# Gated delta rule in a decoder kernel: a head's output work moved among the next head's inverse levels, and corrections written to upper bank halves

## The chip, the cores and the metric

The kernel is one program on one core of a Trainium2 chip. It runs twelve blocks of a small decoder one after the other. The metric is the device time of one execution in microseconds, as the median of several runs.

## What is computed

The change touches one of the twelve blocks, the gated delta rule. Cut to what matters, with 1024 tokens seen as 16 sequences of 64, width 128 and 8 heads:

```python
q = l2norm(silu(x @ Wq)); k = l2norm(silu(x @ Wk)); v = silu(x @ Wv)
beta = sigmoid(x @ Wb); g = -exp(A_log) * softplus(x @ Wa + dt_bias)
def step(S, inp):                      # over the 64 tokens of a sequence
    S = S * a_t                        # a_t = exp(g_t)
    delta = (v_t - k_t @ S) * beta_t
    S = S + outer(k_t, delta)
    return S, (q_t @ S) * DK ** -0.5
o = rms_norm(o) * o_norm_w * silu(x @ Wg)
x = x + o.reshape(b, s, H * DV) @ Wo
```

The kernel does not walk over the 64 tokens. It writes the recurrence of a sequence as a 64x64 triangular system and inverts it.

## The kernel before

All of it is in `delta_heads` (from L1700). The tokens lie in 8 tiles of 128, two sequences to a tile, and most steps are done in two halves `g` of four tiles. The heads follow each other in a Python loop that is unrolled into one instruction stream for each engine: PE (`tensor` block), ACT (`scalar`), POOL (`gpsimd`) and DVE (`vector`). The order on an engine is the order of the code, and semaphores named in `per` tie the engines together. PSUM has eight banks of 512 columns; `PS[:, b, :]` is bank b.

One head, by the names that the prediction uses:

- **projected, silued**: `project_tile` (L1821) makes a 128x512 product of q, k, v and gate for each of 8 tiles, in banks 6 and 7 in turn; ACT applies Silu (L1977). The next head's tiles are projected late in this head.
- **turned**: K and Q are transposed (L1864, L1869) and copied by ACT (L1993).
- **row weights**: squares of q and k (POOL L2046 for tiles 0 to 3, DVE L2093 for tiles 4 to 7), their sums (L2097, L2102), reciprocals, `weights` (L2106). POOL scales the decays with them (L2063).
- **gram, lower, level0**: K by K (L1857), times the decays (`lower`, L2125), then the first level of the inverse (L2130, L2131) and its transpose on PE (`other`, L1904). POOL masks `lower` for each level into `CC` (L2068).
- **levels 1 to 4**: PE makes y = CC X' (L1840), ACT copies it (L2003), PE makes the corrections of X' (`t_corrected`) and X (`x_corrected`), DVE subtracts them (L2146, L2152). Level 2 is followed by `pairs` of the next head (L1833), level 3 by its decays.
- **scale_values** (L2110, L2111): DVE scales v by row, 128x1024; before level 1.
- **z, w, v, mixed**: four groups of products after the inverse (L1848, L1840). DVE subtracts v from z (`delta`, L2156).
- **output**: statistics of the result (L2164 to L2172), a root on ACT (L2021), factors (L2176, L2177), then `normalise` (L2182, 8 instructions with the gate `GW` that POOL makes in `gates`, L2054), transposes on PE (`turn_out`, L1883), copies by ACT (L2026), `project_out` (L1890) and the addition to the residual (`add_out`, L2118). Normalising stands at the end of the head; turning and projecting stand in the next head around `other`.

Of the kernel before, what the change touches and what calls it, by code (L numbers as in the profile page):

```python
# [149 lines left out]
def decoder_kernel(nc, d, out, first=0, last=12):  # L150
# [19 lines left out]
    with ctx:  # L170
# [1539 lines left out]
        def delta_heads():  # L1710
# [21 lines left out]
            corner = lambda g, rows, t: PS[rows, g, (t % 4) * SEQ:(t % 4 + 1) * SEQ]  # L1732
            SIDES = [slice(b * SEQ, (b + 1) * SEQ) for b in range(PER)]
# [35 lines left out]
            def table_decays(dve, s):  # L1769
# [26 lines left out]
            per = dict(projected=8, silued=8, squared=1, inverted=1, weights=1, qk_rooted=1, scaled=1,  # L1796
# [4 lines left out]
                       ocopied=2, out=2, added=2)  # L1801
            gram_bank = lambda h: 4 if h == 0 else 6
            with phase(*per, "vec", "table_logits", "table_act", "table_vec") as (block, s):
# [10 lines left out]
                def _(pe):  # L1814
                    def project_tile(h, t):

                        if t >= 2:
                            waits(pe, h)("silued", t - 1)
                        elif h > 0:
                            waits(pe, h)("decayed", t + 1)  # L1820
                        pe.matmul(PS[:, 6 + t % 2, :], HT[:, t * P:(t + 1) * P], W4[:, bass.ts(h, HALF)],  # L1821
                                  start=True, stop=True).then_inc(s["projected"], 1)
# [13 lines left out]
                    def products(bank, left, right, g):  # L1836

                        for t in range(4 * g, 4 * g + 4):
                            for rows in SIDES:
                                mm = pe.matmul(corner(bank, rows, t), blocks(left)[rows, t, :], blocks(right)[rows, t, :],  # L1840
# [36 lines left out]
                    def turn_out(h):  # L1877
                        if h < H - 1:
                            waits(pe, h + 1)("tcopied", 2)
                        for g in range(2):  # L1880
                            waits(pe, h)("onormed", g + 1)
                            for t in range(4 * g, 4 * g + 4):
                                mm = pe.transpose(square(2 + g, t), OO[:, t, :], ident)  # L1883
# [10 lines left out]
                    def head(h, more):  # L1894
                        at = waits(pe, h)
                        if h > 0:
                            turn_out(h - 1)
                        else:
                            at("tcopied", 1)
# [7 lines left out]
                        if h > 0:  # L1907
                            project_out(h - 1)
                        at("decayed", 2)
                        at("tcopied", 2)  # L1910
                        at("lower", 2)
                        for g in range(2):
                            mm = feature_products(6 + g, KH, QH, g)
                        mm.then_inc(s["inner"], 1)
                        for l in range(1, LV):
                            at("masked", l)
                            for g in range(2):
# [5 lines left out]
                                products(g, CC[l], XXT, g).then_inc(s["ymade"], 1)  # L1923
                            for g in range(2):
# [3 lines left out]
                                elif h > 0:  # L1928
# [601 lines left out]
```

## Time and profile before

| | us |
|---|---|
| median of 3 runs | 1496.01 |
| lowest, highest | 1495.65, 1500.74 |
| profiled execution | 1499.28 |
| its span | 1497.4 |
| mean granted TensorE clock in it | 0.905 |

A page of the profile gives, for each engine, busy time and groups of instructions; the timeline lists instructions in order of time with the idle time before them and what ended it; the table of stretches gives busy time and granted clock between two moments. A granted clock of 1.00 is 2.4 GHz and 0.50 is 1.2 GHz. A PE matmul in fp32 shows as two records with a weight load each (PEld). The delta rule lies between about 980 and 1354 us of the span.

### The profile page before, as it was taken

How to read it: one execution, taken by the hardware profiler on the slowest of the kernel's cores; microseconds unless marked ns; L12 is line 12 of the kernel's file. 1: busy time of each engine (PE TensorE's matmuls, PEld its weight loads, DVE VectorE, ACT ScalarE, POOL GpSimd, SP SyncE). 2: the span in 40 equal slices, each digit the busy share in tenths (PEclk: the TensorE clock that was granted, in tenths of full speed). 3: DMA queues.
4: the chain of work that ended last, by engine and by line, in shares of the span. 5: the costliest groups of instructions: out<-in, count | busy, mean ns of one | idle time of the engine just before them, and what ended most of it. 6: DMA issues, size and time to landing. Idle time of an engine off the chain costs nothing. (4 is left out here: it accounts for less than half of the span.)

```text
span 1497.4 us, 32592 instructions
## 1 busy us (share of the span) xinstructions
PE 1155.6 (77%) x13668; PEld 776.8 (52%) x13668; DVE 784.7 (52%) x2080; ACT 549.3 (37%) x952; POOL 285.4 (19%) x270
## 2 busy tenths in 40 slices
PE   2788899888886777781958769578988888978851
PEld 2456444465564444561735428436766666765621
DVE  5756333475565442473137663445456545463757
ACT  3445322254352223350415302154344444423540
POOL 0220000022110000014212015422333422330200
PEclk8899999999999999995889899789888899989985
DMA  5300667100000000004110323300000000000000
GB/s 201 136 2 3 154 190 196 28 2 2 2 3 1 2 2 1 1 2 153 50 37 2 96 74 99 92 30 2 2 3 2 2 1 3 2 2 1 2 0 14
DMA packets 31266, 59.80 MB, mean 40 GB/s; under 512 B 4456, under 2 KB 19432, under 8 KB 30768
## 3 DMA queue, kind: packets, MB, share of 16 engines
q1 hardware_dynamic: 25872, 46.52, 10.8%
q10 hardware_dynamic: 2688, 6.70, 1.2%
q0 software_dynamic: 2560, 4.49, 1.0%
q8 instruction: 109, 1.79, 0.5%
q14 instruction: 37, 0.30, 0.1%
HBM read 52.42 MB, written 9.77 MB: 42 GB/s over the span
## 5 line engine op out<-in xcount | busy, mean ns | idle before, releaser
L293 PE MATMUL PS<-identb,onesb 128*128 128x512 bf16 x467 | 133.5, 429 | 94.1 <-PEq L166 44.3
L680 POOL TENSOR_TENSOR BIG<-KT,CS 128x512 f32<-128x512 f32 x64 | 64.4, 1038 | 494.3 <-SPq L166 466.5
L293 PEld LDWEIGHTS PS<-identb,onesb 128*128 128x128 bf16 x467 | 46.4, 108 | 156.1 <-issue 92.1
L774 DVE TENSOR_REDUCE BIG<-PS 128x16 f32<-128x1024 f32 x64 | 78.4, 1225 | 66.7 <-PE PS L721 65.0
L820 ACT ACTIVATE BIG<-BIG 128x1024 f32<-128x1024 f32 x64 | 67.6, 1057 | 71.9 <-DVE BIG L775 71.9
L747 PE MATMUL PS<-VD,BIG 128*64 128x18 f32 x2048 | 71.4, 212 | 12.9 <-ACT BIG L814 12.0
L1531 DVE TENSOR_TENSOR BIG<-BIG 128x1024 f32<-128x1024 f32 x32 | 39.2, 1225 | 79.1 <-ACT BIG L1523 66.6
L775 DVE TENSOR_TENSOR BIG<-PS,BIG 128x1024 f32<-128x1024 f32 x64 | 78.4, 1224 | 2.2
L747 PEld LDWEIGHTS PS<-VD,BIG 128*64 128x64 f32 x2048 | 66.7, 138 | 23.8 <-issue 20.0
L814 ACT ACTIVATE BIG<-PS 128x512 f32<-128x512 f32 x128 | 69.5, 594 | 19.6 <-PE PS L734 18.2
L734 PE MATMUL PS<-CS,BIG 128*128 128x128 f32 x512 | 68.1, 276 | 0.9 <-ACT BIG L820 0.9
L1821 PE MATMUL PS<-BIG,HT 128*128 128x512 f32 x128 | 63.4, 637 | 5.3 <-ACT BIG L1977 5.3
L1523 ACT ACTIVATE BIG<-PS 128x1024 f32<-128x1024 f32 x32 | 32.8, 1025 | 80.8 <-PE PS L1501 80.8
L1484 PE MATMUL PS<-BIG 128*128 128x512 f32 x128 | 60.4, 594 | 2.7 <-DVE BIG L1531 2.7
L1501 PE MATMUL PS<-HT,BIG 128*128 128x512 f32 x128 | 60.0, 592 | 0.0
L734 PEld LDWEIGHTS PS<-CS,BIG 128*128 128x128 f32 x512 | 56.5, 141 | 5.8 <-ACT BIG L820 4.2
L2003 ACT ACTIVATE EXTRA<-PS 128x256 f32<-128x256 f32 x64 | 24.6, 384 | 90.8 <-PE PS L1840 88.9
L1605 PE MATMUL PS<-WT,BIG 128*16 128x128 f32 x504 | 26.6, 284 | 35.6 <-DVE BIG L1651 34.9
L1977 ACT ACTIVATE BIG<-PS 128x512 f32<-128x512 f32 x64 | 38.1, 597 | 38.4 <-PE PS L1821 38.4
L1840 PE MATMUL PS<-BIG,EXTRA 64*64 64x64 f32 x1280 | 50.2, 222 | 2.4 <-DVE BIG L2146 2.4
L2146 DVE TENSOR_TENSOR BIG<-BIG,PS 128x256 f32<-128x256 f32 x64 | 26.8, 418 | 40.8 <-PE PS L1840 39.7
L721 PE MATMUL PS<-BIG,QT 32*64 32x256 f32 x1024 | 44.6, 399 | 4.0 <-DVE BIG L775 2.7
(446 smaller groups left out, 2465.3 us busy)
## 6 DMA issues: line engine op xcount, KB each, us to landing
BIG<-gates_dram SPq DMA_DIRECT2D x64, 256.0 KB, 4.2
BIG<-L2f_w_dram SPq DMA_DIRECT2D x48, 128.0 KB, 3.5
WT<-weights_dram ACTq DMA_DIRECT2D x1, 4685.5 KB
BIG<-L0f_w_dram SPq DMA_DIRECT2D x16, 256.0 KB, 3.3
BIG<-L1f_w_dram SPq DMA_DIRECT2D x16, 256.0 KB, 5.8
BIG<-L3a_w_dram SPq DMA_DIRECT2D x1, 2048.0 KB, 7.4
xs_dram<-slots_dram SPq DMA_DIRECT2D x1, 1300.0 KB, 12.4
EXTRA<-xs_dram SPq DMA_DIRECT2D x15, 81.2 KB, 2.1
```

The source lines that it names most:

```text
L293: pe.matmul(PS[:, bank, :].rearrange("p (r k) -> p r k", r=4), onesb[:, :], identb[:, :].unsqueeze(1).broadcast_to([P, 4, P]), start=True, ...
L680: pool.tensor_tensor(KM[t], KT[:, t * P:(t + 1) * P].unsqueeze(1).broadcast_to([P, GROUPS, P]), cst("gmask").unsqueeze(2).broadcast_to([P, ...
L734: mm = pe.transpose(PS[:, 4 + half, (j % 4) * P:(j % 4 + 1) * P], EX[t % 3][:, j * P:(j + 1) * P], ident)
L747: mm = pe.matmul(mixed[q, 2 * j:2 * j + 2, :], PT[t % 2][:, j, q], VD[:, PER * t + b, j, :, :], start=True, stop=True)
L774: c.step(dve.tensor_reduce(m, S, AX.X, ALU.max))
L775: dve.tensor_tensor(four(EX[t % 3]), S, m.unsqueeze(3).broadcast_to([P, 4, 4, SEQ]), ALU.subtract)\
L814: act.activation(PT[t % 2][:, 4 * half:4 * half + 4, :], PS[:, 4 + half, :].rearrange("p (j q) -> p j q", j=4), ACT.Copy)\
L820: act.activation(EX[t % 3], EX[t % 3], ACT.Exp).then_inc(s["exped"], 1)
L1484: pe.matmul(PS[:, 6 + h, :], W2[u][:, c * P:(c + 1) * P], HID[c % 2][:, h * HALF:(h + 1) * HALF], start=False, stop=False, skip_group_chec ...
L1501: mm = pe.matmul(PS[:, 2 * (c % 2) + h, :], W1[unit % 2][:, c * P:(c + 1) * P], HT[:, h * HALF:(h + 1) * HALF], start=True, stop=True)
L1821: pe.matmul(PS[:, 6 + t % 2, :], HT[:, t * P:(t + 1) * P], W4[:, bass.ts(h, HALF)], start=True, stop=True).then_inc(s["projected"], 1)
L1840: mm = pe.matmul(corner(bank, rows, t), blocks(left)[rows, t, :], blocks(right)[rows, t, :], start=True, stop=True)
```

## The change

The output work of head h leaves the end of head h and the start of head h+1 and is cut in pieces: statistics end and mean squares after level 1 of head h+1, factors and the first half of normalising after level 2, the second half after level 3, `turn_out` in level 4 between y and the corrections, `project_out` after w, `add_out` after level 4. The result stays in banks 4 and 5 until then, so the corrections `t_corrected`, which had those banks, go to columns 256 to 511 of banks 0 and 1. `scale_values` moves from before level 1 to before level 4. Both `lower` products now come ahead of all of level 0, and PE does `inner` ahead of `other`. The projections use banks 6, 7, 4, 5, 6, 7, 6, 7, all eight stand together ahead of v, and the transposes of the next head stand between v and mixed. All squares are made by POOL. ACT loads the root's table in level 1, Exp's in level 2 and Silu's in level 3.

```diff
@@ PE: project_tile, head
-                        if t >= 2:
-                            waits(pe, h)("silued", t - 1)
-                        elif h > 0:
+                        if t >= 4:
+                            waits(pe, h)("silued", t - 3 if t < 6 else t - 1)
+                        elif t >= 2 and h > 1:
+                            waits(pe, h - 2)("added", t - 1)
+                        elif t < 2 and h > 0:
                             waits(pe, h)("decayed", t + 1)
-                        pe.matmul(PS[:, 6 + t % 2, :], HT[:, t * P:(t + 1) * P], W4[:, bass.ts(h, HALF)],
+                        pe.matmul(PS[:, project_bank[t], :], HT[:, t * P:(t + 1) * P], W4[:, bass.ts(h, HALF)],
...
+                            if l == LV - 1 and h > 0:
+                                turn_out(h - 1)
                             for g in range(2):
                                 at("ycopied", 2 * (l - 1) + g + 1)
...
-                                products(4 + g, XX, YY, g).then_inc(s["t_corrected"], 1)
+                                products(upper_corner, g, XX, YY, g).then_inc(s["t_corrected"], 1)
...
+                        if h > 0:
+                            project_out(h - 1)
                         if more:
-                            for t in range(4):
+                            for t in range(TILES):
                                 project_tile(h + 1, t)
+                            waits(pe, h + 1)("silued", 4)
+                        if h > 0:
+                            waits(pe, h - 1)("added", 2)
                         for g in range(2):
                             at("zcopied", g + 1)
                             at("wcopied", g + 1)
                             wide_products(4 + g, WW, tiles(ZZ), g).then_inc(s["vmade"], 1)
                         if more:
-                            for t in range(4, TILES):
-                                project_tile(h + 1, t)
+                            turn(h + 1)
@@ ACT: head
+                            if l == 1:
+                                act.activation(small[:, 739:740], idle[:, :], ACT.Sqrt)
+                            elif l == 2:
+                                root_norms(h)
+                                if h > 0:
+                                    root_out(h - 1)
+                                if more:
+                                    act.activation(small[:, 741:742], idle[:, :], ACT.Exp)
+                            elif l == 3 and more:
                                 decays(h + 1)
+                                act.activation(idle[:, :], idle[:, :], ACT.Silu)
@@ POOL
+                    def squares(h):
+                        for n in range(2):
+                            waits(pool, h)("silued", 4 * n + 4)
+                            tiles_of = slice(4 * n, 4 * n + 4)
+                            pool.tensor_tensor(SQ2[:, tiles_of], SIL[:, tiles_of, 0:2, :], SIL[:, tiles_of, 0:2, :], ALU.mult)\
+                                .then_inc(s["squared"], 1)
@@ DVE: levels
                         for l in range(1, LV):
+                            if l == LV - 1:
+                                scale_values(h)
...
+                            if h > 0 and l == 1:
+                                mean_squares(h - 1)
+                            elif h > 0 and l == 2:
+                                out_factors(h - 1)
+                                normalize_out(h - 1, 0)
+                            elif h > 0 and l == 3:
+                                normalize_out(h - 1, 1)
+                        if h > 0:
+                            add_out(h - 1)
```

`gates` on POOL is unchanged: it waits for the second half of normalising of the head before (`onormed`, 2), since it overwrites `GW`.

DVE in a middle head, around the end of the levels. Before, levels 3 and 4 and what follows (L2146 and L2152 subtract corrections, L2156 is delta, L2097 sums squares, L2093 makes squares, L2164 statistics):

```order
L2146 TENSOR_TENSOR BIG2<-BIG2,PS 128x256
L2152 TENSOR_TENSOR BIG2<-BIG2,PS 128x256
L2146 TENSOR_TENSOR BIG2<-BIG2,PS 128x256 x2
L2156 TENSOR_TENSOR EXTRA<-EXTRA,PS 128x512 x2
L2097 TENSOR_REDUCE ROOM<-ROOM 128x8
L2093 TENSOR_TENSOR ROOM<-BIG0 128x1024
L2164 BN_STATS stats<-PS 128x6 x8
```

The same place now (L2172 and L2178 subtract, L2142 is half of normalising, L2115 and L2116 are `scale_values`, L2123 `add_out`, L2191 delta, L2106 sums squares):

```order
L2172 TENSOR_TENSOR BIG2<-BIG2,PS 128x256
L2178 TENSOR_TENSOR BIG2<-BIG2,PS 128x256
L2142 SCALAR_TENSOR_TENSOR XNR<-PS,ROOM,KT 128x128 x4
L2115 TENSOR_TENSOR ROOM<-ROOM 128x8
L2116 TENSOR_TENSOR BIG0<-BIG0,ROOM 128x8x128
L2172 TENSOR_TENSOR BIG2<-BIG2,PS 128x256 x2
L2123 TENSOR_TENSOR XR<-XR,PS 128x512 x2
L2191 TENSOR_TENSOR EXTRA<-EXTRA,PS 128x512 x2
```

Half of normalising and both instructions of `scale_values` now stand between level 3's and level 4's subtractions, and `add_out` ahead of delta.

PE from the inverse's last product to the start of the next head. Before (L1848 is z, v and mixed in turn, L1840 w, L1821 the projections, L1864 and L1869 the transposes, L1857 gram, L1883 `turn_out`):

```order
L1848 MATMUL PS<-BIG 64x128 x16
L1840 MATMUL PS<-BIG 64x64 x16
L1821 MATMUL PS<-BIG,HT 128x512 x4
L1848 MATMUL PS<-EXTRA 64x128 x16
L1821 MATMUL PS<-BIG,HT 128x512 x4
L1848 MATMUL PS<-EXTRA,BIG 64x128 x16
L1864 MATMUL PS<-CS,BIG 128x128 x8
L1869 MATMUL PS<-CS,BIG 128x128 x8
L1857 MATMUL PS<-BIG 64x64 x16
L1883 MATMUL PS<-CS,XNR 128x128 x8
```

The same place now (L1885 is `turn_out`, then level 4's corrections L1844, z, w, L1892 `project_out`, L1825 the projections, L1861 gram and inner):

```order
L1885 MATMUL PS<-CS,XNR 128x128 x8
L1844 MATMUL PS<-EXTRA,BIG 64x64 x16
L1852 MATMUL PS<-BIG 64x128 x16
L1844 MATMUL PS<-BIG 64x64 x16
L1892 MATMUL PS<-EXTRA,BIG 128x128 x8
L1825 MATMUL PS<-BIG,HT 128x512 x8
L1852 MATMUL PS<-EXTRA 64x128 x16
L1868 MATMUL PS<-CS,BIG 128x128 x8
L1873 MATMUL PS<-CS,BIG 128x128 x8
L1852 MATMUL PS<-EXTRA,BIG 64x128 x16
L1861 MATMUL PS<-BIG 64x64 x32
```

`project_out` stands ahead of the projections, all eight of these ahead of v, and no output work is left between gram and the next head's first level.

## Rows read from the trace of the kernel before

**Rows 1.** The page: its first line.

```profile
span 1497.4 us, 32592 instructions
```

**Rows 2.** Table of stretches, the delta rule: stretch, length, busy by engine, granted clock.

```profile
975.00:1355.00 380.00, 324.70 (x5164) 250.12 (x5162) 201.79 (x548) 160.60 (x290) 121.53 (x96) 0.90 0.01 3
```

**Rows 3.** Timeline, DVE: start, us, instruction; first lower of heads, last addition.

```profile
1004.20 0.42 DVE L2125 TENSOR_TENSOR BIG<-PS,BIG 128x256 f32<-128x256 f32 x1 [2.65 <-POOL BIG L2063]
...
1046.23 0.42 DVE L2125 TENSOR_TENSOR BIG<-PS,BIG 128x256 f32<-128x256 f32 x1
...
1136.77 0.41 DVE L2125 TENSOR_TENSOR BIG<-PS,BIG 128x256 f32<-128x256 f32 x1
...
1181.53 0.42 DVE L2125 TENSOR_TENSOR BIG<-PS,BIG 128x256 f32<-128x256 f32 x1
...
1314.99 0.41 DVE L2125 TENSOR_TENSOR BIG<-PS,BIG 128x256 f32<-128x256 f32 x1
...
1352.65 0.69 DVE L2118 TENSOR_TENSOR XR<-XR,PS 128x512 f32<-128x512 f32 x1 [1.02 <-PE PS L1890]
```

**Rows 4.** Timeline of head 3, PE: corrections of levels 1, 2, 3; z; projections.

```profile
1147.12 0.54 PEld L1840 LDWEIGHTS PS<-EXTRA,BIG 64*64 64x64 f32 x16 [0.15 <-ACT EXTRA L2003]
...
1150.65 0.55 PEld L1840 LDWEIGHTS PS<-EXTRA,BIG 64*64 64x64 f32 x16
...
1155.40 0.54 PEld L1840 LDWEIGHTS PS<-EXTRA,BIG 64*64 64x64 f32 x16 [0.15 <-ACT EXTRA L2003]
...
1159.70 1.75 PEld L1848 LDWEIGHTS PS<-BIG 64*64 64x64 f32 x32 [0.26 <-issue]
...
1162.56 3.86 PE L1821 MATMUL PS<-BIG,HT 128*128 128x512 f32 x8
```

**Rows 5.** Timeline of head 3, end of level 0: POOL's masks, DVE's subtraction, project_out.

```profile
1138.51 2.56 POOL L2068 TENSOR_TENSOR EXTRA<-BIG,CS 128x512 f32<-128x512 f32 x2 [3.31 <-DVE BIG L2125]
1138.93 1.20 DVE L2131 TENSOR_TENSOR BIG<-CS,BIG 128x256 f32<-128x256 f32 x1
...
1141.23 3.48 PEld L1890 LDWEIGHTS PS<-EXTRA,BIG 128*128 128x128 f32 x16
```

**Rows 6.** Timeline of head 3, and line L2111 over all heads (ns min/median/max).

```profile
1146.69 0.16 DVE L2110 TENSOR_TENSOR ROOM<-ROOM 128x8 f32<-128x8 f32 x1
1146.85 1.09 POOL L2075 TENSOR_TENSOR BIG<-BIG,CS 128x512 f32<-128x512 f32 x1 [2.71 <-DVE BIG L2135]
1146.88 2.15 DVE L2111 TENSOR_TENSOR BIG<-BIG,ROOM 128x1024 f32<-128x1024 f32 x1
```

```profile
L2111 DVE TENSOR_TENSOR BIG<-BIG,ROOM x8: 2070/2140/2147, 1011.6 to 1324.8; 128x1024 f32<-128x1024 f32 x8
```

**Rows 7.** Two lines of POOL over all heads: gates, squares.

```profile
L2054 POOL TENSOR_TENSOR KT<-BIG,RW x8: 2353/2356/2361, 1015.7 to 1328.9; 128x1024 f32<-128x1024 f32 x8
```

```profile
L2046 POOL TENSOR_TENSOR ROOM<-BIG x8: 1892/1892/1893, 994.4 to 1300.6; 128x1024 f32<-128x1024 f32 x8
```

**Rows 8.** Timeline of head 2, DVE: statistics, sum, weights, normalising.

```profile
1129.09 1.68 DVE L2164 BATCH_NORM_STATS2 stats<-PS 128x6 f32<-128x128 f32 x8
...
1131.97 1.21 DVE L2102 TENSOR_REDUCE ROOM<-ROOM 128x8 f32<-128x1024 f32 x1
...
1133.71 0.17 DVE L2106 TENSOR_TENSOR ROOM<-ROOM 128x8 f32<-128x8 f32 x1
...
1134.69 2.16 DVE L2182 SCALAR_TENSOR_TENSOR XNR<-PS,ROOM,KT 128x128 f32<-128x128 f32 x8
```

**Rows 9.** Table of stretches: around head 3's start, then in head 0.

```profile
1132.50:1135.90 3.40, 0.00 (x0) 0.00 (x0) 3.23 (x11) 1.41 (x3) 1.18 (x2) 0.80 0.00 0
1136.00:1144.50 8.50, 7.46 (x55) 6.50 (x56) 4.68 (x11) 1.96 (x4) 5.63 (x5) 0.50 0.00 0
```

```profile
1008.30:1011.60 3.30, 3.30 (x61) 3.18 (x61) 1.34 (x2) 0.67 (x2) 3.30 (x5) 0.50 0.00 0
```

**Rows 10.** Timeline of head 3, ACT: Exp's table after level 2.

```profile
1151.20 1.28 ACT L2005 ACT_TABLE_LOAD   x1
```

More of the change, by code:

```diff
@@ L1834, in pairs, with products @@
                             mm.then_inc(s["pairs"], 1)
-                    def products(bank, left, right, g):
+                    def products(place, bank, left, right, g):
                         for t in range(4 * g, 4 * g + 4):
                             for rows in SIDES:
-                                mm = pe.matmul(corner(bank, rows, t), blocks(left)[rows, t, :], blocks(right)[rows, t, :],
+                                mm = pe.matmul(place(bank, rows, t), blocks(left)[rows, t, :], blocks(right)[rows, t, :],
                                                start=True, stop=True)
@@ L1895, in head @@
                         at = waits(pe, h)
[L1896 to L1899, printed above, removed]
+                        at("decayed", 2)
+                        at("tcopied", 2)
+                        at("lower", 2)
+                        for g in range(2):
+                            mm = feature_products(6 + g, KH, QH, g)
+                        mm.then_inc(s["inner"], 1)
                         for g in range(2):
@@ L1993, in copy_turned, with root_out, copy_out @@
                             act.activation(halves(dst), PS[:, bank:bank + 2, :], ACT.Copy).then_inc(s["tcopied"], 1)
+                    def root_out(h):
+                        waits(act, h)("mean_squares", 1)
+                        act.activation(RO, RO, ACT.Sqrt, bias=EPS, scale=1.0 / P).then_inc(s["o_rooted"], 1)
+                    def copy_out(h):
+                        for g in range(2):
+                            waits(act, h)("oturned", g + 1)
+                            act.activation(half(OX, g), PS[:, 4 + g, :], ACT.Copy).then_inc(s["ocopied"], 1)
                     def head(h, more):
@@ L2019, in head @@
                             copy_turned(h + 1)
-                        at("mean_squares", 1)
-                        act.activation(RO, RO, ACT.Sqrt, bias=EPS, scale=1.0 / P).then_inc(s["o_rooted"], 1)
-                        if more:
-                            root_norms(h + 1)
-                        for g in range(2):
-                            at("oturned", g + 1)
-                            act.activation(half(OX, g), PS[:, 2 + g, :], ACT.Copy).then_inc(s["ocopied"], 1)
                     table_functions(act, s)
@@ L2126, in head @@
                                 .then_inc(s["lower"], 1)
+                        for g in range(2):
                             at("lower", g + 1)
-                            quad = lambda m: m.unsqueeze(1).broadcast_to([P, 4, SEQ])
                             four = lambda m: quarter(m, g).rearrange("p (t f) -> p t f", t=4)
```

111 lines of the change are left out of this document (44 added, 67 removed).

## The prediction, made before the changed kernel had run

> **What bounds the kernel now.** I read the page first: one core, a span of 1497.4 us [rows 1]. Then the table of stretches, for the share of the block that changes: the delta rule holds 380 us, with PE busy for 325, DVE for 202 and a granted clock of 0.90 [rows 2]. No engine is full, so the time is a chain through PE, ACT and DVE, and I followed it in the timeline. Head 0 begins (first `lower`) at 1004.20, head 1 at 1046.23, head 7 at 1314.99, and the last addition ends at 1353.34 [rows 3]. Head 0 takes 42.03 us, the six heads behind it 268.76 (44.79 each), head 7 and the tail 38.35. I count everything in one head, head 3 (1136.77 to 1181.53, 44.76 us), from its first `lower`.
>
> Head 3 falls into six parts [rows 3, 4]: first lower to level 1's corrections 10.35; to level 2's 3.53; to level 3's 4.75; to z 4.30; to the projections 2.86; from there to the next head's first lower 18.97.
>
> Two things beside the chain matter. **First, DVE and POOL hold each other up.** DVE's L2111 reads two SBUF tensors of 1024 columns. It is issued 0.03 us after POOL's mask, and in all 8 heads takes 2.07 to 2.15 us [rows 6]: POOL's 1.09, then 1.07 of its own. L2131, 256 columns, takes 1.20 beside a mask [rows 5], against the 0.41 to 0.42 of rows of that size [rows 3]. So such a DVE instruction waits for POOL's to end. DVE instructions with one operand in PSUM show no such wait. **Second, the clock.** PE does nothing from 1132.5 to 1135.9, the clock falls within that, and stays at 0.50 (1.2 GHz) for the 8.5 us behind it [rows 9]. Head 0 has a low stretch of 3.3 us at the same place.
>
> **The change, part by part (head 3, PE at 2.4 GHz unless said).**
>
> *First lower to level 1's corrections.* `turn_out` and `project_out` leave this place. What is left is DVE's chain. Both `lower` come first, so POOL is released at about 0.84 us and its masks alternate with DVE's four level 0 instructions; three of them now wait where one did. Multiplying ends at 1.1; the mask (0.94 of pure work: 2.56 for two, less two waits for DVE [rows 5]) ends at 2.03, the subtraction 0.30 later at 2.33, a mask to 3.27, the multiplication 3.57, a mask to 4.51, the subtraction 4.81. PE starts the second half of `other` at 4.87, its copy ends at 5.98, the second y starts at 6.03, the corrections at 6.5. So 10.35 becomes 6.5: **-3.85**.
>
> *Level 1 to level 2.* `scale_values` is gone from here. Levels without it take 3.03; this one took 3.53: **-0.5**. Mean squares (about 1.4 us of small DVE work, three instructions of it exposed to a mask) end at about level 2's first subtraction, 0.3 late, which the next wait absorbs. ACT's table load [rows 10] is 1.28 plus 0.20 for the dummy, and starts 0.64 behind the corrections: done at 2.1, wanted at 2.6. If that cover went, it would cost its excess. Level 2 to level 3 keeps its 4.75, with `pairs` (1.7) as cover for factors and half of normalising (0.27 an instruction, from 2.16 for eight [rows 8]).
>
> *Level 3 to z.* DVE's last subtraction of level 3 starts 2.12 behind the corrections, the second half of normalising ends at 3.6. POOL's `gates` waits for just that, starts 0.08 later, and is 2.35 long [rows 7]. Behind normalising DVE has L2110, then `scale_values` proper. This is the pattern of rows 6 again: POOL was released there by the DVE instruction ahead of L2110, and won all 8 times. So the scaling waits to 6.05 and ends at 7.12. Level 4's subtractions stand behind it, though their products are there at 4.85; z follows 0.57 after the first: 7.6 instead of 4.30, **+3.3**. `turn_out` (0.92) is hidden inside it. PE stands idle for 2.6 us.
>
> *z to the projections.* `project_out` comes between: 3.48 at 1.2 GHz [rows 5], so 1.7 at 2.4: **+1.7**.
>
> *Projections to the next first lower.* Four tiles take 3.80 to 3.86 [rows 4], of which 0.4 is latency: 0.86 a tile. Eight, with 0.17 for a bank, take 7.05, and the last Silu ends at 8.0. Two halves of v (1.75 [rows 4]), 0.2 latency and 0.69 of subtraction: delta ends at 9.76. POOL's second squares take 1.89 [rows 7] where DVE took 1.23, but end at 9.95, behind delta and the first sum (1.21 [rows 8]), which run to 10.95. Second sum to the weights: 1.91, to 12.85. Statistics 1.68 [rows 8], to 14.55. Transposes, mixed and gram (to 13.4 on PE) and the scaling on POOL (to 14.2) are hidden. 18.97 becomes 14.55: **-4.4**; the 2.16 of normalising, the root, the squares and the factors have left this place.
>
> Sum at 2.4 GHz: -3.85 - 0.5 + 3.3 + 1.7 - 4.4 = **-3.75**, a head of 41.0.
>
> *The clock.* That sum has no low stretch, and the idle times are not gone. From the end of gram to the second half of `other` PE has 1.5 us of work in 6.0, in three gaps. In head 0 it had gaps of about 2 and 1.4 us with little between, and the clock fell [rows 9]. Then level 1 runs at half speed: its waiting products cost 1.16, and half of what is left of the low stretch comes on top. Bounds 1.2 and 3.0, I take **+2.2**. PE's new gap of 2.6 us in level 4 is shorter than the 3.4 of [rows 9] and longer than the first gap of head 0, which the clock survived. If it falls, z, w and `project_out` lose half of a stretch like head 0's, 1.7, or 3.0 if it stays low for longer; if not, nothing. I take **+1.6**. A middle head then costs 44.8: the gain is given back.
>
> *The ends.* Head 0 has no output work of another head, so neither the wait behind `gates` nor `project_out`: 38.6, **-3.4**. Its projections have four banks at the start, two tiles less in a row: 2 x 0.86, **-1.7**. Head 7 has nothing of a next head to cover with: `project_out` and the additions stand openly ahead of v (+2.6), the level 4 wait and the clock are there too, and the normalising at the very end stays: **+5.8**.
>
> Total: -1.7 - 3.4 + 6 x 0.0 + 5.8 = **+0.7**. The sum is made on the profiled execution, 1499.28, so 1500.0; that execution lies 3.3 over the median of 1496.01, so the forecast is **1496.7**.
>
> One rule bears on a term. The Trainium skill (ScalarE: Activation LUTs, "What ACT_TABLE_LOAD costs") puts every switch of table set at about 2.66 us, 1.28 of load and 1.38 of draining behind it. Here the row shows 1.28, with the dummy right behind it [rows 10]. With the page's figure the load in level 1 would end after the copies of level 2 are wanted; that is rival E.
>
> **Rivals.**
>
> A, the forecast: the stall behind `gates` eats what the moved work saves, the clock the rest. 1497, own range 1489 to 1504.
>
> B, DVE gets in ahead of `gates`, or is not held by it: then z comes at 5.5, 2.1 earlier, PE's gap is 0.5 and the clock stays: 3.7 less in each of 7 heads, -26: **1471**. Against it: 8 of 8 heads in [rows 6]. For it: `gates` was never seen beside such a DVE instruction.
>
> C, the stall is there but the clock survives it: -1.6 x 7: **1485**.
>
> D, slower: the clock falls at both places in nearly every head and comes back late. Then a head pays 3.0 and 2.1 instead of 2.2 and 1.6, 1.3 more, in 7 heads +9: **1506**. It decides against the kernel once the two together cost over 3.75 a head. For it: head 3 stayed low for over 8.5 us [rows 9].
>
> E, a table switch holds ACT for twice the row's 1.28: level 1's load ends at 3.4 behind the corrections, 0.8 after it is wanted, in 7 heads +6: **1502**. The row speaks against it.
>
> That the change does not do what it says is ruled out by the order of the instructions.
>
> **How the numbers follow.** Chances: A 0.40, B 0.16, C 0.20, D 0.20, E 0.02, 0.02 for others. A measurement can tell about 0.5%, 7.5 us, from no change. Faster than 1488.5: B, most of C, a tail of A: 0.35. Slower than 1503.5: most of D and tails: 0.21. Within: 0.44. The range must reach C and D and the near edge of B, and takes in errors of about 0.5 us a head in my chain: 1470 to 1508. Cases of both signs hold much of the chance, so A's own range stands above.
>
> **What would show each step.** The first lowers of middle heads 44 to 45 us apart; head 0 under 39.5. `scale_values` (L2116) over 3 us long beside `gates`, from head 1 on; if it is near 1.2, B. Two to three of the four level 0 instructions of DVE longer than 0.8. A low clock around level 0 and 1, and in some heads from level 4's gap into z. Projections in one row of some 7 us, and the statistics right ahead of the next first lower. I am wrong if a middle head is under 42 or over 47, or if any ACT load is waited for.

## The result, and where the time went

The changed kernel takes 1463.2 us, the median of 4 runs (1458.98 to 1467.82), beside 1495.9 us for the kernel before (4 runs): a ratio of 0.977, 95% interval 0.974 to 0.980. The forecast was 1496.7 and its range began at 1470, so the kernel is faster than any case of the prediction, rival B at 1471 included.

The first line of the page of the kernel after, beside [rows 1]:

```profile
span 1460.2 us, 32576 instructions
```

The profiled execution took 1462.17 us, 1.0 below its median; the one of before lay 3.3 above its own. Its span is 37.2 us shorter, while the medians differ by 32.7; the parts below are those of the two profiled executions. The timeline of the kernel after, DVE, gives the first `lower` of the heads (now L2152) and the last addition, beside [rows 3]:

```profile
998.78 1.00 DVE L2152 TENSOR_TENSOR BIG<-PS,BIG 128x256 f32<-128x256 f32 x2 [1.53 <-POOL BIG L2074]
...
1036.98 0.76 DVE L2152 TENSOR_TENSOR BIG<-PS,BIG 128x256 f32<-128x256 f32 x2
...
1117.63 0.76 DVE L2152 TENSOR_TENSOR BIG<-PS,BIG 128x256 f32<-128x256 f32 x2
...
1156.46 0.76 DVE L2152 TENSOR_TENSOR BIG<-PS,BIG 128x256 f32<-128x256 f32 x2
...
1275.92 0.76 DVE L2152 TENSOR_TENSOR BIG<-PS,BIG 128x256 f32<-128x256 f32 x2
...
1313.76 0.69 DVE L2123 TENSOR_TENSOR XR<-XR,PS 128x512 f32<-128x512 f32 x1 [0.21 <-PE PS L1892]
```

| part of the delta rule (us) | before | after | forecast |
|---|---|---|---|
| PE's first instruction of it (980.88, now 979.34) to head 0's first lower | 23.3 | 19.4 | 21.6 |
| head 0 | 42.0 | 38.2 | 38.6 |
| six middle heads, each | 44.79 | 39.82 | 44.8 |
| head 7 and tail | 38.35 | 38.53 | 44.15 |

The six middle heads give 29.8 us of the gain, head 0 and the start 7.7; head 7 takes 0.2 back, and 0.1 is lost outside the delta rule. But the middle heads are not alike: 40.27, 40.38, 38.83, 40.26, 40.38, 38.82. The one from 1117.63 to 1156.46 is a short one. Its PEld rows (weight loads) for the corrections of levels 1, 2, 3 and 4, for z and for the first projection, the places of [rows 4] and level 4's:

```profile
1124.10 0.55 PEld L1844 LDWEIGHTS PS<-EXTRA,BIG 64*64 64x64 f32 x16
...
1127.13 0.54 PEld L1844 LDWEIGHTS PS<-EXTRA,BIG 64*64 64x64 f32 x16 [0.15 <-ACT EXTRA L2011]
...
1131.88 0.54 PEld L1844 LDWEIGHTS PS<-EXTRA,BIG 64*64 64x64 f32 x16 [0.15 <-ACT EXTRA L2011]
...
1136.11 1.01 PEld L1844 LDWEIGHTS PS<-EXTRA,BIG 64*64 64x64 f32 x32 [0.17 <-issue]
...
1137.37 1.75 PEld L1852 LDWEIGHTS PS<-BIG 64*64 64x64 f32 x32 [0.26 <-issue]
...
1142.01 0.30 PEld L1825 LDWEIGHTS PS<-BIG,HT 128*128 128x128 f32 x2
```

| part (us) | forecast at 2.4 GHz | this head |
|---|---|---|
| first lower to level 1's corrections | 6.5 | 6.47 |
| to level 2's | 3.03 | 3.03 |
| to level 3's | 4.75 | 4.75 |
| to z | 7.6 | 5.49 |
| to the projections | 4.6 | 4.64 |
| to the next first lower | 14.55 | 14.45 |
| sum | 41.0 | 38.83 |

Five of six parts are as forecast to 0.1 us. The sixth is 2.1 short, and these rows of the same timeline (DVE, POOL and PEld) say why:

```profile
1134.35 1.12 DVE L2142 SCALAR_TENSOR_TENSOR XNR<-PS,ROOM,KT 128x128 f32<-128x128 f32 x4
...
1135.38 0.15 DVE L2115 TENSOR_TENSOR ROOM<-ROOM 128x8 f32<-128x8 f32 x1
...
1135.57 1.23 DVE L2116 TENSOR_TENSOR BIG<-BIG,ROOM 128x1024 f32<-128x1024 f32 x1
1135.61 3.40 POOL L2065 TENSOR_TENSOR KT<-BIG,RW 128x1024 f32<-128x1024 f32 x1 [8.13 <-DVE XNR L2142]
1136.84 0.89 DVE L2172 TENSOR_TENSOR BIG<-BIG,PS 128x256 f32<-128x256 f32 x2
```

The scaling (L2116) is 0.04 us ahead of `gates` (L2065). It takes 1.23, and `gates` takes 3.40 instead of the 2.35 of [rows 7]: POOL waits for DVE, not DVE for POOL. Lines L2116 and L2065 over all heads (the numbers after the count are ns, least, median, most):

```profile
L2116 DVE TENSOR_TENSOR BIG<-BIG,ROOM x8: 1224/1226/1227, 1017.9 to 1293.6; 128x1024 f32<-128x1024 f32 x8
```

```profile
L2065 POOL TENSOR_TENSOR KT<-BIG,RW x8: 2357/3398/3403, 1008.8 to 1293.6; 128x1024 f32<-128x1024 f32 x8
```

So DVE wins in all seven heads in which the two meet. The other thing is the clock. The table of stretches (stretch, length, busy by engine PE, PEld, DVE, ACT and POOL, granted clock) around the start of a long head and of the short one, and inside the first of them:

```profile
1155.50:1164.50 9.00, 5.55 (x136) 5.04 (x134) 6.24 (x12) 2.00 (x5) 7.87 (x9) 0.87 0.01 2
1116.50:1125.50 9.00, 5.54 (x168) 5.02 (x166) 6.98 (x15) 2.27 (x5) 7.86 (x9) 1.00 0.00 0
1162.30:1165.60 3.30, 3.30 (x64) 3.17 (x62) 0.68 (x2) 2.37 (x5) 3.30 (x4) 0.50 0.02 5
```

The busy times of the first two are alike and the granted clock is not: in a long head a part of this stretch runs at the lower level (0.50, 1.2 GHz), in the short one nothing does. Before, the stretch at a head's start ran at 0.50 for 8.5 us [rows 9]. Over the whole block, the stretch of [rows 2]:

```profile
975.00:1355.00 380.00, 334.64 (x5317) 257.87 (x5316) 208.25 (x576) 174.76 (x317) 137.82 (x104) 0.96 0.01 2
```

That left two questions: why DVE wins here where POOL won in [rows 6], and how the gain divides into work moved, this race, and the clock.

### The profile page after: what moved, and what is told of

It reads as the page before. It is cut to its first block and busy times, and to the rows that moved or that the text cites. A ratio compares the mean times of both kernels' runs of the same rounds, so it can differ in the third digit from the quotient of the medians.

```text
span 1460.2 us, 32576 instructions
## 1 busy us (share of the span) xinstructions
PE 1135.6 (78%) x13668; PEld 765.6 (52%) x13668; DVE 776.9 (53%) x2064; ACT 548.9 (38%) x960; POOL 301.6 (21%) x278
## 5 line engine op out<-in xcount | busy, mean ns | idle before, releaser
L1531 DVE TENSOR_TENSOR BIG<-BIG 128x1024 f32<-128x1024 f32 x32 | 39.2, 1226 | 80.8 <-ACT BIG L1523 68.2
L1825 PE MATMUL PS<-BIG,HT 128*128 128x512 f32 x128 | 59.3, 615 | 1.9 <-ACT BIG L1976 1.9
L1844 PE MATMUL PS<-BIG,EXTRA 64*64 64x64 f32 x1280 | 53.8, 234 | 0.1
L1976 ACT ACTIVATE BIG<-PS 128x512 f32<-128x512 f32 x64 | 37.8, 598 | 29.8 <-PE PS L1825 29.7
L1844 PEld LDWEIGHTS PS<-BIG,EXTRA 64*64 64x64 f32 x1280 | 48.0, 149 | 1.0 <-ACT BIG L2007 0.6
L2172 DVE TENSOR_TENSOR BIG<-BIG,PS 128x256 f32<-128x256 f32 x64 | 27.0, 421 | 36.6 <-PE PS L1844 34.8
```

The lines of the kernel that those rows point to most:

```text
L1825: pe.matmul(PS[:, project_bank[t], :], HT[:, t * P:(t + 1) * P], W4[:, bass.ts(h, HALF)], start=True, stop=True).then_inc(s["projected"], 1)
L1844: mm = pe.matmul(place(bank, rows, t), blocks(left)[rows, t, :], blocks(right)[rows, t, :], start=True, stop=True)
```

## The experiments

Times are medians, ratios are against the kernel before on the same chip. "Middle heads" are the six distances from head 1's first lower to head 7's. Three batches of kernels ran; the kernel before had 1494.1, 1496.9 and 1496.2 us in them.

**The kernel after again**, as the yardstick of the first batch.

> The changed kernel once more, to have it on the same chip as the three others. All theories expect 0.974 to 0.980 of the kernel before, and L2116 at 1.22 to 1.23 us.

1462.92 us (1458.25 to 1473.79), ratio 0.979 (0.976 to 0.982). Middle heads 40.37, 38.83, 40.18, 40.37, 38.83, 40.22: the lengths recur, though not in the same heads. First lower of head 0 to that of head 7 is 276.6 us, as against 277.1 in the first profile.

**One semaphore instead of two.** In the kernel after, `gates` waits at its place for Silu and then for normalising; the mask of [rows 6] waited for one semaphore only. Here the Silu wait is taken at the head's start.

```diff
@@ POOL: gates
-                        waits(pool, h)("silued", TILES)
                         if h > 0:
                             waits(pool, h - 1)("onormed", 2)
@@ POOL: head
                         at = waits(pool, h)
+                        at("silued", TILES)
                         at("decayed", 1)
```

> The changed kernel; POOL's wait for the Silus stands at the start of the head instead of ahead of the gates, so the gates wait for one semaphore and not for two. Theory 1 (POOL came 0.07 us late to the shared access because it had two waits to pass): POOL now starts 0.08 behind the last normalising instruction, ahead of L2116; L2116 takes 3.4 to 3.6 us in heads 1 to 7, z comes 2.1 us later in each, with or without a lower clock behind it: 15 to 26 us slower than the changed kernel, ratio to before 0.986 to 0.995. Theory 2 (POOL was late for another reason, its 9.7 us of idle time or the kind of instruction that released it): nothing changes, L2116 stays at 1.22, ratio within 0.3% of the changed kernel.

1476.78 us (1473.65 to 1478.26), ratio 0.988 (0.986 to 0.990), 14 us slower than the kernel after beside it, just under the 15 at which the expected range began. Its timeline at the same place:

```profile
1137.76 0.86 DVE L2142 SCALAR_TENSOR_TENSOR XNR<-PS,ROOM,KT 128x128 f32<-128x128 f32 x3
...
1138.70 2.35 POOL L2064 TENSOR_TENSOR KT<-BIG,RW 128x1024 f32<-128x1024 f32 x1 [8.06 <-DVE XNR L2142]
1138.73 3.40 DVE L2116 TENSOR_TENSOR BIG<-BIG,ROOM 128x1024 f32<-128x1024 f32 x1
...
1142.57 1.53 PEld L1852 LDWEIGHTS PS<-BIG 64*64 64x64 f32 x28 [2.30 <-DVE BIG L2116]
```

Normalising ends at 1138.62 (start and length of the first row) and POOL starts 0.08 behind it; in the kernel after it ends at 1135.47 and POOL starts 0.14 behind. DVE, which starts 0.10 to 0.11 behind in both, falls between the two. Now DVE waits out `gates` in seven heads, 3.41 instead of 1.23, and undisturbed heads take 40.86 beside the prediction's 41.0. This is the stall that was forecast, made by removing one wait. The other middle heads had low stretches: 42.18, 42.33 and 44.09, 1.0 us a head over all six. Two of the low stretches (1182 to 1188 and 1226 to 1232) lie at level 4's new gap, as the prediction said they might, for 1.5 us each.

The mask of [rows 6], with one wait in the kernel before, also starts 0.08 behind the end of its releaser (1146.77), which the timeline of that kernel has as

```profile
1146.08 0.69 DVE L2135 TENSOR_TENSOR BIG<-PS,BIG 128x512 f32<-128x512 f32 x1 [0.40 <-PE PS L1857]
```

**The reverse, in the kernel before.** One more wait ahead of the mask of [rows 6].

```diff
@@ POOL: head, kernel before
                             if l == 3:
...
+                                at("silued", TILES)
                                 at("attn", 1)
```

> The kernel before, with one wait more on GpSimd ahead of the attention mask: for the silu of the same head, which is long done. So the mask (2.56 us, released together with VectorE's sum of squares L2111) waits for two semaphores where it waited for one. Theory 1 (who comes first to two operations that one event releases is settled by a start 0.07 us later on the engine that waits for two semaphores): in heads 1 to 7 VectorE's sum of squares takes 1.22 us instead of 2.15, in rows 6 seven or eight of eight, and a head is 0.5 to 1.0 us shorter; 1487 to 1491 us. Rival (the extra wait costs nothing measurable, and the after kernel's win has another reason, such as that its VectorE's operation lies first in the queue): the sum of squares stays at 2.1 us and the time within 2 us of the kernel before.

1497.36 us (1492.80 to 1507.24), ratio 1.000 (0.997 to 1.003). The line of the scaling (L2112 here) over all heads, and the timeline in one of them:

```profile
L2112 DVE TENSOR_TENSOR BIG<-BIG,ROOM x8: 1224/1225/2071, 1010.9 to 1322.6; 128x1024 f32<-128x1024 f32 x8
```

```profile
1188.65 0.69 DVE L2136 TENSOR_TENSOR BIG<-PS,BIG 128x512 f32<-128x512 f32 x1 [0.52 <-PE PS L1857]
...
1189.45 1.23 DVE L2112 TENSOR_TENSOR BIG<-BIG,ROOM 128x1024 f32<-128x1024 f32 x1
1189.49 2.14 POOL L2076 TENSOR_TENSOR BIG<-BIG,CS 128x512 f32<-128x512 f32 x1 [2.95 <-DVE BIG L2136]
```

(The expectation calls this instruction a sum of squares; it is the scaling of the values, L2111 in [rows 6], and the mask beside it takes 1.09, not 2.56.) The theory's mechanism is confirmed: POOL starts 0.15 behind its releaser, and DVE wins in all seven heads where one event releases both. The eighth is head 0, where the mask follows another POOL instruction, here and in the kernel before; so [rows 6] held seven races and not eight. The total did not move: 1487 to 1491 us was expected. Head 7's rows, before and here, say where the gain went: `project_out` at the head's start, then the corrections of levels 1 and 2:

```profile
1319.45 3.18 PEld L1890 LDWEIGHTS PS<-EXTRA,BIG 128*128 128x128 f32 x16
...
1325.00 0.55 PEld L1840 LDWEIGHTS PS<-EXTRA,BIG 64*64 64x64 f32 x16 [0.15 <-ACT EXTRA L2003]
...
1328.53 0.54 PEld L1840 LDWEIGHTS PS<-EXTRA,BIG 64*64 64x64 f32 x16
```

```profile
1316.84 3.48 PEld L1890 LDWEIGHTS PS<-EXTRA,BIG 128*128 128x128 f32 x16
...
1322.87 0.54 PEld L1840 LDWEIGHTS PS<-EXTRA,BIG 64*64 64x64 f32 x16 [0.15 <-ACT EXTRA L2003]
...
1325.90 0.54 PEld L1840 LDWEIGHTS PS<-EXTRA,BIG 64*64 64x64 f32 x16 [0.16 <-ACT EXTRA L2003]
```

Level 1 to level 2 takes 3.03 where it took 3.53, in every head from 1 on: the 0.5 of the forecast is there. But from the first lower (1314.99 before, 1312.38 here) to level 1's corrections it is 10.49 where it was 10.01, because TensorE's clock stays at 0.50 until 8.4 us after the first lower instead of 7.3. In heads 5 to 7 that low stretch is 10.2 us long where it was 6.8. Over all executions the mean granted clock is 0.903 here and 0.907 in the kernel before (medians of 12 and 23). So a longer low stretch took the gain back. Whether the shorter level 1 brings it about or it fell so by chance is open, since this kernel was not run with the clock held up.

**Scaling ahead of the release**, on the kernel with one semaphore.

```diff
@@ DVE: levels, on top of the run with one semaphore
-                            if l == LV - 1:
+                            if l == LV - 1 and h == 0:
                                 scale_values(h)
...
                             elif h > 0 and l == 3:
+                                scale_values(h)
                                 normalize_out(h - 1, 1)
```

> The kernel after, with GpSimd's gates waiting for one semaphore at the place (as in the run with one wait, where VectorE's scaling took 3.41 us in seven heads and the kernel 1476.8 us), and in heads 1 to 7 the scaling of the values moved ahead of the last four normalisations, so that it is done before the event that releases the gates. Theory 1 (all of the 14 us came from the scaling being issued at the moment that releases the gates): the scaling takes 1.22 us in eight of eight, the gates lie beside subtractions that read one operand from PSUM, third corrections to z stays 5.5 us, a middle head 38.8 to 40.4 us; 1459 to 1466 us. Rival (the gates, now started 0.07 us earlier, block whatever VectorE issues next): a subtraction of level 4 takes over 2 us and the time stays at 1472 to 1478 us.

1471.24 us (1467.72 to 1474.84), ratio 0.983 (0.978 to 0.987). The race is gone, as expected: `gates` 2.36, the scaling 1.22 in all eight heads. But undisturbed heads take 40.15, 1.3 more than in the kernel after. PE's rows show who pays:

```profile
1132.68 1.22 DVE L2116 TENSOR_TENSOR BIG<-BIG,ROOM 128x1024 f32<-128x1024 f32 x1
...
1134.99 0.42 PEld L1885 LDWEIGHTS PS<-CS,XNR 128*128 128x128 f32 x4 [1.61 <-DVE XNR L2142]
...
1136.31 0.89 DVE L2172 TENSOR_TENSOR BIG<-BIG,PS 128x256 f32<-128x256 f32 x2 [1.37 <-PE PS L1844]
```

`turn_out` (L1885) stands ahead of level 4's corrections in PE's queue and waits for normalising, which the scaling now delays by its 1.38. In the kernel after the scaling runs beside `turn_out`. Neither theory had this wait: the first was right that there is no stall, and missed with its 1459 to 1466 us; the rival's 1472 lies near, by another mechanism than its own.

**Normalising back at the head's end.** All else of the change stays; the root that normalising needs moves with it on ACT.

```diff
@@ DVE: levels
-                            if h > 0 and l == 1:
-                                mean_squares(h - 1)
-                            elif h > 0 and l == 2:
-                                out_factors(h - 1)
-                                normalize_out(h - 1, 0)
-                            elif h > 0 and l == 3:
-                                normalize_out(h - 1, 1)
...
@@ DVE: end of the head, behind the statistics
                         c.join()
+                        mean_squares(h)
+                        out_factors(h)
+                        for g in range(2):
+                            normalize_out(h, g)
```

> The kernel after, with the mean squares, the factors and the eight normalisations of each head back at its own end (the turning and the projecting stay in the next head). Theory (the head's end is the path, and this work hides among the levels at no price): projections to the next lower triangle goes from 14.45 us to 18 or 19 us, the levels keep their 3.0 and 4.75 us, so 3.5 to 4.5 us more in each of seven heads: 1484 to 1497 us. Rival (the levels pay for it, so what goes from them gives back most of it): the levels 2 to 4 get shorter by over 2 us a head and the kernel is at 1463 to 1475 us.

1492.15 us (1488.77 to 1506.69), ratio 0.997 (0.994 to 1.000). Middle heads 43.99 to 44.36, with a low stretch at each head's start. From the first delta subtraction to the next first lower it is 10.3 us where the short head of the kernel after has 6.1, and the levels keep their 3.0 and 4.75. From the projections it is 18.57, as the theory had it. So the place of normalising is nearly the whole gain; the rest of the change, alone, gives 0.3% with an interval that reaches 1.000.

**The same with the clock held up.** Busy products in PE's idle stretches; they write a bank that is free and compute nothing used.

```diff
@@ PE, on top of normalising at the end
                             mm.then_inc(s["other"], 1)
+                            if g == 0:
+                                busy(pe, 1, 7)
...
                             gram(h + 1)
+                            busy(pe, 1, 22)
```

> The kernel after with its normalising back at each head's end (1492.2 us, middle heads 44.2 to 44.4 us, TensorE's clock 0.50 for some microseconds around each head's first level), and with bf16 products that compute nothing used in TensorE's idle stretches: 22 behind the gram products, 7 between the halves of the products with the diagonal. It separates what the place of the normalising costs by itself from what the clock costs beside it. Theory: 4.1 us are the path's own (projections to next lower triangle 10.3 us where the kernel after has 6.1 from its delta on), 1.4 us the clock's, as in the low heads of the kernel after (40.3 against 38.8): middle heads at 42.9 to 43.1 us, 1481 to 1485 us. Rival (low clock is no cost of its own, the heads are bound by VectorE and GpSimd there): middle heads stay over 44 us.

1484.00 us (1479.58 to 1500.77), ratio 0.994 (0.991 to 0.997). All six middle heads 42.68 or 42.69, granted clock 1.00 throughout them. Its timeline shows what the head's end consists of, step by step:

```profile
1116.89 1.68 DVE L2192 BATCH_NORM_STATS2 stats<-PS 128x6 f32<-128x128 f32 x8
...
1118.60 0.64 DVE L2128 BATCH_NORM_AGGREGATE mv<-stats 128x2 f32<-128x6 f32 x8
...
1119.88 0.30 ACT L1999 ACTIVATE ROOM<-ROOM 128x8 f32<-128x8 f32 x1 [2.30 <-DVE ROOM L2132]
...
1120.65 2.16 DVE L2143 SCALAR_TENSOR_TENSOR XNR<-PS,ROOM,KT 128x128 f32<-128x128 f32 x8
1122.73 0.75 DVE L2153 TENSOR_TENSOR BIG<-PS,BIG 128x256 f32<-128x256 f32 x2
```

From the end of the statistics (1118.57) to the first lower (1122.73) there are 4.16 us of small steps, a root and eight normalisations on DVE's chain.

**The kernel before with the clock held up.**

```diff
@@ PE, kernel before
                             gram(h + 1)
+                            busy(pe, 4, 18)
```

> The kernel before, with 18 bf16 products that compute nothing used behind the gram products of each head, into a bank that is free there, where TensorE otherwise idles about 4 us before the next head. It asks how much of the change's gain the clock alone would have given without it. Theory: the low stretch around the head's boundary (6.8 to 10.2 us a head) goes, which was worth 1.6 us of out-projection and 0.6 us or more of other products: middle heads at 42 to 42.6 us instead of 44.5, 1478 to 1484 us; the change itself then is worth 3.2 to 3.8 us a head at full clock. Rival (corrections wait for VectorE's additions and ScalarE's copies, not for TensorE): middle heads at 44 us or more, 1492 us or more.

1492.93 us (1486.25 to 1495.49), ratio 0.997 (0.995 to 0.999). A miss in the time: the products kept the clock up in three middle heads only. But those three show what was wanted. Table of stretches around the start of such a head and of one that fell:

```profile
1045.00:1058.00 13.00, 11.03 (x181) 8.46 (x180) 10.23 (x23) 3.24 (x9) 8.47 (x9) 1.00 0.00 1
1177.90:1191.00 13.10, 11.13 (x182) 10.09 (x180) 7.55 (x13) 2.73 (x6) 7.85 (x7) 0.74 0.01 3
```

All three heads at full clock take 42.65; the others take 44.22 to 45.55. So a low stretch around the first level costs this kernel 1.6 to 2.9 us.

**The kernel after with the clock held up**: busy products in the same two places.

```diff
@@ PE, kernel after
                             mm.then_inc(s["other"], 1)
+                            if g == 0:
+                                busy(pe, 1, 7)
...
                             gram(h + 1)
+                            busy(pe, 1, 6)
```

> The changed kernel with bf16 products of no use (six behind gram, seven behind the first half of other, 0.21 us each) in PE's two gaps around level 0; they write a bank that is free there. Theory 1 (the low clock there costs 1.4 to 1.5 us in each head where it falls, 3 in head 0, and nothing else differs between heads of 38.8 and of 40.3 us): all middle heads take 38.8 us, the clock is 1.00 around level 0, 7 to 11 us faster than the changed kernel. Rival (the longer heads have another cause, or the filler delays inner and other): the same or slower by up to 3 us.

1457.33 us (1452.73 to 1469.22), ratio 0.976 (0.972 to 0.979). All six middle heads 38.82, and head 0's first lower to head 7's 269.2 us instead of 276.6. The two medians differ by 5.6 us, with intervals that overlap: the 7.4 us in the traces is shown, the same in the median only indicated.

**Level 0 of the first half ahead of the second `lower`**, on the kernel after.

```diff
@@ DVE: head
                             dve.tensor_tensor(quarter(LL, g), PS[:, gram_bank(h) + g, 0:256], quarter(DL, g), ALU.mult)\
                                 .then_inc(s["lower"], 1)
-                        for g in range(2):
                             at("lower", g + 1)
```

> The changed kernel with level 0 of the first half ahead of the second half's lower again, as before the change. Theory 1 (both lowers first lets three DVE instructions of level 0 wait for POOL masks of 1.1 us): one L2158 in two and no L2157 waits; first lower to level 1's corrections 5.0 to 5.2 us instead of 6.5, 9 to 12 us faster than the changed kernel, more if the clock then falls less. Rival (PE is bound there by inner and other, or the masks come late for level 1): within 3 us of the changed kernel.

1447.91 us (1441.68 to 1459.08), ratio 0.970 (0.966 to 0.974), 15 us faster than the kernel after beside it, where 9 to 12 and more was expected. Its timeline at a head's start:

```profile
1111.96 0.42 DVE L2152 TENSOR_TENSOR BIG<-PS,BIG 128x256 f32<-128x256 f32 x1
1112.42 0.42 DVE L2156 TENSOR_TENSOR BIG<-BIG,CS 128x256 f32<-128x256 f32 x1
1112.88 0.43 DVE L2157 TENSOR_TENSOR BIG<-CS,BIG 128x256 f32<-128x256 f32 x1
1113.22 0.42 DVE L2152 TENSOR_TENSOR BIG<-PS,BIG 128x256 f32<-128x256 f32 x1
1113.67 0.42 DVE L2156 TENSOR_TENSOR BIG<-BIG,CS 128x256 f32<-128x256 f32 x1
1113.72 2.56 POOL L2079 TENSOR_TENSOR EXTRA<-BIG,CS 128x512 f32<-128x512 f32 x2 [2.05 <-DVE BIG L2152]
...
1114.13 1.20 DVE L2157 TENSOR_TENSOR BIG<-CS,BIG 128x256 f32<-128x256 f32 x1
...
1117.28 0.54 PEld L1844 LDWEIGHTS PS<-EXTRA,BIG 64*64 64x64 f32 x16
```

POOL's masks need both `lower` and so start only at 1.76 us; by then DVE has done three of its four level 0 instructions unhindered, and one waits where three do in the kernel after. The corrections start 5.32 us in instead of 6.47. Five middle heads take 37.67, one 38.68. From head 0's first lower to head 7's it is 14.7 us less than in the kernel after beside it: 8 of them are seven times this 1.15, and the rest is low clock, which here fell in one middle head and there in four. The change had given this order up for `lower` twice in a row; undoing that piece is the best single edit found.

**Both together.**

```diff
@@ PE, on top of level 0 interleaved
                             gram(h + 1)
+                            busy(pe, 1, 10)
```

> The kernel with level 0 of the first half ahead of the lower triangle of the second half (1447.9 us, middle heads 37.67 us), with ten bf16 products of 512 columns into a bank that holds nothing then, behind the gram products of each head. They compute nothing that is used. Theory (the clock is already at its upper level in the middle heads there, only the ends of the phase have low stretches): middle heads stay at 37.67 us, head 0 at 34.9 us; 1444 to 1448 us. Rival (the products hold up TensorE's corrections of level 1, which now come 1.15 us earlier than in the kernel after): first lower triangle to corrections goes from 5.3 us to over 6, the kernel at 1450 to 1458 us.

1444.95 us (1441.07 to 1459.47), ratio 0.967 (0.962 to 0.972). All six middle heads 37.67, as expected; head 0 took 35.85 instead of 34.9, with a low stretch. It ran in another batch than the last kernel and the intervals overlap, so the 3 us between them is not settled. Both beat the change, and either is the version to take.

## Why the prediction was wrong

Head lengths without any low clock, one kernel beside another, give the account that the prediction lacked:

| kernel | full-clock middle head, us |
|---|---|
| before | 42.65 |
| all of the change but normalising's place | 42.68 |
| the change with one semaphore at `gates` (DVE loses) | 40.86 |
| the change with scaling ahead of the release | 40.15 |
| the change | 38.82 |
| the change with level 0 interleaved | 37.67 |

The change is worth 3.83 us a head at full clock (42.65 to 38.82); the other 1.14 of the 4.97 is low clock that no longer occurs, 2.14 us a head before (44.79 less 42.65) and 1.00 after (39.82 less 38.82).

The same full-clock heads by the prediction's parts, from the runs with the clock held up:

| part (us) | before | normalising at the end | the change |
|---|---|---|---|
| first lower to level 1's corrections | 8.25 | 6.46 | 6.47 |
| to level 2's | 3.53 | 3.03 | 3.03 |
| to level 3's | 4.75 | 4.75 | 4.75 |
| to z | 4.30 | 5.23 | 5.49 |
| to the projections | 2.85 | 4.64 | 4.63 |
| to the next first lower | 18.97 | 18.57 | 14.45 |

So the rest of the change is worth nothing as a whole, but is not idle: it takes 2.7 us off three parts of a head, and `turn_out` and `project_out` at their new places put 2.7 on two others.

By the prediction's steps:

- **First lower to level 1's corrections, -3.85: right** (6.47 for 6.5), with three waits for masks as forecast. The base of the subtraction, 10.35, held a low stretch: at full clock it is 8.25, so 2.1 of this term is clock and 1.8 the work. It also took the change's order for the only one; in the other, 1.15 more was to be had.
- **Levels 1 to 3: right.** Statistics, factors, the table loads and half of normalising lie under them at no price. The head with normalising at its end has the same 3.0 and 4.75.
- **Level 3 to z, +3.3: this is the step that failed.** "This is the pattern of [rows 6] again: POOL was released there by the DVE instruction ahead of L2110, and won all 8 times. So the scaling waits to 6.05". The mechanism was right, its winner wrong. The two starts are 0.04 us apart; `gates` has two waits ahead of it and the mask of [rows 6] one, and that puts POOL 0.06 later. The measured step is 5.49, +1.2. That rest is not the race: level 4's corrections start 4.23 behind level 3's where it was 3.03, since `turn_out` stands ahead of them (0.9) and waits for the second half of normalising (0.3). The prediction had `turn_out` hidden under the stall, and without the stall it is not. With the second wait taken away the forecast 41.0 came as 40.86. This is 2.1 us a head, some 15 us over seven heads; the single run gave 14.
- **z to the projections, +1.7, and projections to the next first lower, -4.4: right** (4.64 and 14.45).
- **The clock, +2.2 and +1.6 a head: failed too.** The first was the right place and a size too high in two ways: a low stretch costs 1.4 to 1.6 here, and it came in four of six heads, not in each. The second never came in the kernel after, since its cause, the gap in level 4, was not there; where the gap was made, it came in two of six heads for 1.5. Together 1.0 us was measured for 3.8: 2.8 us a head.
- **The two misses add up:** 2.1 and 2.8, and 0.1 in the other parts, are the 4.98 by which a middle head came in under 44.8, so 29.9 us for six heads. A middle head under 42 and a scaling near 1.2 were the prediction's own signs of being wrong and of rival B, and both came.
- **The ends.** Head 0 came at 38.2 for 38.6. The start gave 3.9 for 1.7. In the second profile of the same kernel it takes 22.2 instead of 19.4, with TensorE's clock at 0.50 for 6.8 us of it, as before, and not for 3.4; so up to 2.8 of it differs between executions of one kernel, and 1.1 is left for the change. Head 7 was put at +5.8 and measured +0.2. The open `project_out` and additions are there (its delta comes 26.3 us in, where it came at 25.0, with level 4 reached 1.4 earlier: 2.65 for 2.6); the stall is not, and behind delta it is 1.1 shorter than before, for which the sum had no term (the clock is at 0.50 for 3.4 us there, and was for 6.8).
- **Rivals.** B was the right mechanism, with z at the 5.5 that it named, and was given too little. Its price took off 3.7 a head, the 2.1 and the second clock term; it kept +2.2 for the first, which was 1.0. That is most of why even B, at 1471, lay 8 us high.
- **The chance, not only the size, was set wrongly.** The evidence "8 of 8" was repeats of one arrangement, seven with the race in them, and not eight draws. The rows themselves said that the margin was 0.03 us, less than any difference between two places could be known to. A race with such a margin was a coin toss with 15 us on it, and the range should have held both sides in full: with B's chance at one half its lower end has to go well under 1471.

The Trainium skill (GPSIMD Engine Reference, "Specifications") says that GpSimd shares its SBUF interfaces with VectorE. The rows agree and show the cost in both directions: the one that comes second waits for most of the first, 3.41 for 1.23 when DVE is second, 3.40 for 2.35 when POOL is. The Trainium skill (ScalarE: Activation LUTs, "What ACT_TABLE_LOAD costs") has each switch of table set cost about 2.66 us. The measurement decides, and has 1.28 with the next activation 0.02 behind it, in the kernel after too:

```profile
1124.76 1.28 ACT L2013 ACT_TABLE_LOAD   x1
...
1126.06 0.20 ACT L2013 ACTIVATE ROOM<-idle 128x1 f32<-128x1 f32 x1
```

So rival E did not come.

## What to carry to other kernels

Ask which work stands alone at a loop's end and whether the next turn's waits can cover it: moving 4.2 us of small vector steps there was the gain, and the rest of this change, taken together, came to nothing. Where one event releases DVE and POOL to work that lies in SBUF alone, count the semaphores that each waits for before naming a winner, and let the loser be the one off the path: one wait more or less moved this kernel by 14 us. Split a measured head into full-clock time and low-clock time before costing an edit, since the two answer to different causes, and a gain in one can go back in the other, as at the mask.

## What the hardware showed that was not expected

- POOL's instruction started 0.08 us behind its releaser when one semaphore was waited for at its place, and 0.14 to 0.15 when two were, though the second had long been reached. That was so at `gates` and at the mask.
- Of the scaling on DVE and `gates` on POOL, the one that started first, by as little as 0.03 us, ran at its usual length (1.23, 2.35), and the other waited for most of that. It was so in both directions.
- The clock falls in some heads and not in others with the same work: in the two heads above, PE was busy for 3.25 and 3.26 of the 6.7 us up to the moment at which the clock falls in the long one, with 96 instructions in each. Which heads fall changes from one execution to the next, and in the kernel after the pattern of two low heads and a full one recurs in both traces. What decides it was not settled.
